# Super row 6 of a symmetric score matrix: the diagonal chunk's lower blocks come transposed through DRAM

## The diff under test

`MIRRORED_TO` is the last super row whose diagonal chunk is computed only in its upper blocks. `mirrored`, `first_moved` and all that depend on them then include row tiles 24 to 27.

```diff
-MIRRORED_TO = 5
+MIRRORED_TO = 6
```

## What the kernel has to compute

```python
h = relu(layernorm(x))
node_att = softmax(h @ node_w, axis=0)
g = h @ edge_w
e = g @ g.T                                  # 4096 x 4096, symmetric
e = where(adj > 0, e, -9e15)
x = x + (adj * (node_att * softmax(e, axis=1))) @ (h @ weight) + bias
h1 = relu(layernorm(x))
x = x + relu((adj @ h1) @ weight1)
```

## Where the time went without the edit

| what | value |
| --- | --- |
| time, median of 3 executions (lowest to highest) | 1823.85 us (1821.39 to 1826.04) |
| the profiled execution: its own time / its span | 1825.88 us / 1824.2 us |
| TensorE (PE) matmul busy | 1784.8 us, 98% |
| VectorE (DVE) busy | 985.2 us, 54% |
| ScalarE (ACT) busy | 720.2 us, 39% |
| DMA queue q1, share of 16 engines | 76.8% |
| chain that ended last, by engine | PE 82%, DMA 5%, DVE 4%, ACT 3%, issue 3% |
| mean granted TensorE clock | 0.996 |

### One profiled run, no edit

One profiled execution on the slowest core, in us unless ns is written; L12 is line 12 of the kernel. 1 busy time (PEld: TensorE's weight loads), 2 busy tenths in 40 slices (PEclk: granted clock), 3 DMA queues, 4 the chain that ended last, 5 costly groups with the idle time before them and its releaser, 6 DMA issues.

```text
span 1824.2 us, 23829 instructions
## 1 busy us (share of the span) xinstructions
PE 1784.8 (98%) x8618; PEld 854.4 (47%) x8618; DVE 985.2 (54%) x2103; ACT 720.2 (39%) x1130; POOL 68.2 (4%) x80
## 2 busy tenths in 40 slices
PE   6999989999999999999999999999999999999998
PEld 3444544444544554444444444444444444444444
DVE  7766366556666666766666767676752333331000
ACT  3322364444544455445645545453531322220000
POOL 0000000000000000000000000000000000000000
PEclk9999999999999999999999999999999999999999
DMA  5112177777878878998898998999989999999300
GB/s 181 41 44 75 57 182 181 201 186 191 196 186 201 213 189 198 225 223 214 192 228 202 224 239 192 237 220 255 220 193 249 300 317 310 308 304 254 89 17 23
DMA packets 570874, 353.76 MB, mean 194 GB/s; under 512 B 445328, under 2 KB 509584, under 8 KB 558480
## 3 DMA queue, kind: packets, MB, share of 16 engines
q1 hardware_dynamic: 570768, 352.40, 76.8%
HBM read 161.22 MB, written 82.05 MB: 133 GB/s over the span
## 4 chain that ended last, share of the span: by engine, by line
PE 82%; DMA 5%; DVE 4%; ACT 3%; issue 3%; SPq 2%; POOL 0%; DVEq 0%; ACTq 0%; POOLq 0%
PE banks L1280 28%; PE banks L1197 27%; PE banks L1328 24%; PE banks L1203 3%; DMA probs<-scores_scratch 1%; ACT probs L659 1%; SPq L424 1%; DVE shared L834 1%; DMA arena<-shared 1%; DMA scores_scratch<-scoresT_sb 1%; DVE probs L998 1%; ACT shared L699 1%; DMA arena<-scoresT_sb 1%; DMA x_sb<-in_x 0%; DVE stats L854 0%
## 5 line engine op out<-in xcount | busy, mean ns | idle before, releaser
L1280 PE MATMUL banks<-s_hi,arena 128*128 128x512 f16 x2048 | 625.2, 380 | 0.0
L1280 PE MATMUL banks<-s_lo,arena 128*128 128x512 f16 x1024 | 389.2, 380 | 0.0
L1280 PEld LDWEIGHTS banks<-s_hi,arena 128*128 128x128 f16 x2048 | 201.0, 98 | 237.8 <-issue 2.9
L1197 PE MATMUL banks<-gT_lo,gT_hi 128*128 128x512 f16 (+1 forms) x576 | 209.7, 366 | 0.0
L1197 PE MATMUL banks<-gT_hi,gT_lo 128*128 128x512 f16 (+1 forms) x576 | 209.7, 366 | 0.0
L1197 PE MATMUL banks<-gT_hi 128*128 128x512 f16 (+1 forms) x576 | 209.4, 366 | 0.2 <-DVE chunk_max L998 0.2
L834 DVE SCALAR_TENSOR_TENSOR shared<-probs,shared 128x512 f16<-128x512 f32 x236 | 163.1, 696 | 83.8 <-ACT shared L699 83.7
L699 ACT ACTIVATE shared<-probs 128x512 f16<-128x512 f32 x236 | 147.9, 628 | 134.4 <-DMA arena<-shared 117.9
L1007 DVE TENSOR_TENSOR probs<-probs,arena 128x512 f32<-128x512 f32 x256 | 175.5, 686 | 42.4 <-ACT probs L659 42.0
L1328 PE MATMUL banks<-gT_hi,arena 128*128 128x512 f16 x512 | 194.0, 379 | 0.0
L1328 PE MATMUL banks<-gT_lo,arena 128*128 128x512 f16 x512 | 194.0, 379 | 0.0
(11 more groups left out here) (98 smaller groups left out, 1701.1 us busy)
## 6 DMA issues: line engine op xcount, KB each, us to landing
arena<-in_adj SPq DMA_DIRECT2D x64, 1024.0 KB, 6.3
s_lo<-in_adj SPq DMA_DIRECT2D x32, 1024.0 KB, 9.7
scores_scratch<-scoresT_sb SPq DMA_DIRECT2D x112, 256.0 KB, 2.7
probs<-scores_scratch SPq DMA_DIRECT2D x112, 256.0 KB, 3.7
adj_scratch<-shared SPq DMA_DIRECT2D x64, 256.0 KB, 5.6
adj_scratch<-shared SPq DMA_DIRECT2D x32, 512.0 KB, 5.6
arena<-in_x SPq DMA_DIRECT2D x8, 1024.0 KB, 5.3
x_sb<-in_x SPq DMA_DIRECT2D x32, 256.0 KB, 3.6
```

The lines of the kernel that those rows point to most:

```text
L1197: last = nc.tensor.matmul(bank, stationary(a, k), moving(b, k), start=(k == 0 and n == 0), stop=(k == KD - 1 and n == 2))
L1280: last = nc.tensor.matmul(att_ps[i % 2], pT[:, c, h, b, :], s[:, j, :], start=(j == 0 and m == 0), stop=(j == TILES - 1 and m == 2))
```

## Timing with the edit

About level: a run takes 0.23% more time than it did.

The changed kernel takes 1827.24 us (median of 20 executions) against 1823.72 us for the kernel before, measured beside it: a ratio of 1.0023, 95% interval 1.0012 to 1.0034, so 2 to 6 us slower. The profiled execution of the changed kernel took 1831.92 us with a span of 1830.1 us.

A forecast was written before the change was run, and what follows sets the result against it. In super row 6, full DMA engines and the loads, masks and copies behind them were taken to hold up nearly full TensorE. 3.4 us of DMA plus 2 us of mirror waits, less about 1.5 us, gave 1828 us (1821 to 1836).

The forecast's parts named there:

- TensorE's saving would mostly become waiting: Super row 6, chunk 7 transposes: of at most 3.1 us TensorE work removed, most becomes longer waiting; about 1.5 us kept.
- The wait for the mirror loads: Masks of chunk 6: late-issued mirror loads in a full queue cost up to 1 us in each of three rows.
- the 3.4 us for bytes: Row tiles 24 to 27: stores and mirror loads add 0.79 MB, costing 3.4 us at 229 GB/s on full DMA engines.
- The way to the other side: Strongest opposite case, super row 6: loads arrive in time, TensorE's 3.1 us count in full, giving 1820.7 us.

## Looking back

### Why the prediction was right, and where its sum was not

**The main cause.** The changed kernel is 0.23% slower (0.12 to 0.34%), and the one cost that the runs show is a new wait: in row tiles 26 and 27 the mask ahead of the row maximum waits for a DMA load that can be issued only late. From the row maximum of row tile 25 to that of 27 the three traced kernels with such a wait took 60.9, 61.4 and 63.3 us, the five without it 59.0 to 59.7. With the loads left out and everything else of the change kept, the time was 1.0004 of the kernel before (0.9990 to 1.0018). With the loads issued three times over to a place for which no mask waits, it was 0.9998 (0.9985 to 1.0012). That this wait is the whole of the 3.5 us is not shown: in the trace of the changed kernel the two rows with the wait are 1.5 us longer than before. The times also overlap: with the wait and full-width scores the kernel took 1.0011 (0.9996 to 1.0026), and without the wait, with the loads sent elsewhere once, 1.0010 (0.9995 to 1.0026).

**TensorE's saving would mostly become waiting: right.** The prediction let TensorE keep some 1.5 of 3.1 us. With the narrower score products alone, and nothing moved or loaded for them, the kernel took 1.0005 of before (0.9990 to 1.0020), which excludes a gain of 3.1 us but not one of 1.5. The three waits at the transposes of chunk 7 grew from 2.10 to 5.64 us, so 3.5 of the 4 us that this kernel saves became waiting: there TensorE meets, once a row, the loop of DMA, VectorE and ScalarE.

**The wait for the mirror loads: the right mechanism, and a size that came out of a wrong step.** It was put at up to 1 us in each of three rows, 2 us in the sum, from 6.7 us between the earliest issue and the need. The masks waited 0, 0.17 and 0.73 us in rows 25 to 27. The step that was wrong: the earliest issue was taken as the moment when the place is free. In the trace of the changed kernel the one queue was then still issuing other transfers in its order (the transpose of h1, a load, a transpose), and the load went out 3.4 us later in row 25 and 3.2 us later in row 27, where it took another 3.38 us to land. That is nearly all of the 6.7 us.

**The term that failed is the 3.4 us for bytes.** The prediction took the full DMA engines (a share of 1.02 at 229 GB/s) to mean that 0.79 MB more must lengthen the stretch by 0.79 MB over 229 GB/s. With the mirror loads issued three times over to a place that nobody reads, 1.2 MB in place of 0.4, the kernel took 0.9998 of before, and at most 1.0012, which is 2.2 us. Of the stores no cost shows: without the moves the kernel took 1.0022 (1.0005 to 1.0039), as with them. That the forecast of 1828 us lies so close to the measured 1827.24 is luck: the term for bytes, of which the runs show nothing, made up for the 1.5 us that TensorE was to keep, of which they show nothing either, and for the 2 of 3.5 us that the two rows with the wait do not hold.

**The way to the other side** was that loads arrive in time and TensorE's 3.1 us count in full. Its first half was tried, by taking the wait away: the time came back to that of before (1.0004 without the loads) and no further; 3.1 us less would be 0.9983, below the interval. So the second half does not follow from the first.

**What stays open.** The waits that can be seen at the mirror masks add up to 0.9 us (0.17 and 0.73), and the way from `make_x1`, the instruction ahead of a row's masks, to the row maximum grew by 0.3 us in row 26 and 0.9 us in row 27. The stretch from the maximum of row 23 to that of row 31 grew by 3.8 us. Rows 24 and 25 became 0.6 us shorter, rows 26 and 27 1.5 us longer, and rows 28 to 31 2.9 us longer (117.3 to 120.2). That last part does not go with the mirror loads: with them left out, rows 28 to 31 took 120.5 us. It goes rather with the moves, the copies and stores of the transposed blocks: 118.4 to 120.5 us in the five traces with them, 117.3 to 118.2 in the three without. The reason was not looked for, and the time without the moves, 1.0022, shows no gain from leaving them out. The clock is a candidate that the runs do not support: between rows 23 and 31 TensorE's granted clock fell twice in the changed kernel, and also twice in the kernel before and twice in the kernel without the loads (`make_y`, twelve matmuls on TensorE, took 3.97 to 4.45 us there in place of 2.75). Single traces scatter, in rows 24 and 25 from 60.3 to 64.1 us without any wait for a mirror load, and the effect itself is small: the interval of the changed kernel overlaps with that of the kernel without the loads and only just meets, at 1.0012, that of the one with tripled loads.

### What to carry to other kernels

Work taken from the busiest engine was worth something only up to the next point where that engine waits for another (3.5 of 4 us became waiting); read the waits in that stretch, not the busy share of 98%. Full DMA engines, at a share of 1.02, did not price a transfer by its bytes: ask when the transfer can be issued at the earliest, what stands ahead of it, and which instruction needs it and how soon. The Trainium skill, page "DMA: Bandwidth & Descriptors", section "Rules for kernel authors", says it as a rule: issue the DMA early and wait on its semaphore late. Here the place in SBUF forbade the first and the row maximum the second, and the trace agrees: the mask of row 27 waited 0.73 us.

### What the runs showed of the hardware that was not expected

Between 64 and 192 KB the size of a store hardly mattered. DMA issues of the changed kernel from 1125 to 1225 us (count, size, median us from issue to landing), the stores in three sizes:

```profile
scores_scratch<-scoresT_sb SPq DMA_DIRECT2D x1, 192.0 KB, 2.3
...
scores_scratch<-scoresT_sb SPq DMA_DIRECT2D x1, 128.0 KB, 2.1
...
scores_scratch<-scoresT_sb SPq DMA_DIRECT2D x1, 64.0 KB, 2.0
```

With a third of the bytes the store landed 0.3 us earlier; each of these is a single store, and those of 256 KB in the same stretch took 3.3 us. The mirror loads landed in 2.6 us for 64 KB and 3.4 us for both 128 and 192 KB. The Trainium skill's page "DMA: Bandwidth & Descriptors", section "Anatomy of one DMA — SWDGE (gpsimd) path", gives a DMA a fixed part of about 2.0 us whatever its size; that is for another issuing path, but the three stores here, issued from SyncE, come near it with 2.0 to 2.3 us.

The length of a wait alone did not tell whether TensorE's granted clock fell to the lower level (1.2 in place of 2.4 GHz) behind it. `make_y`'s twelve matmuls took 4.44 us, at a mean granted clock of 0.61, behind waits of 1.95 us (no mirror loads, row 27), 2.02 us (full width, row 27) and 3.52 us (changed kernel, row 27), but 2.75 us, at 1.00, behind one of 2.37 us (narrow scores alone, row 27), and 2.76 us behind one of 2.91 us (loads sent elsewhere once, row 30).
